# A decoder's last layer norm, done tile by tile

## The edit

TensorE does tile 0 of chunks 14 and 15 first, then tile 1 of both. VectorE norms tile by tile: add, statistics, then 1/sqrt from ScalarE's Sqrt, a reciprocal and one Newton step. Tile 0 is scaled and shifted by its mean on ScalarE, multiplied by the gain row and added to the bias row on GpSimd; tile 1 stays on VectorE. ScalarE runs one Sqrt on a spare column ahead. Each tile is stored when it is done. The first five norms are as before.

```diff
             def ffn_out(n):
                 b, g = divmod(n, NG)
                 pe.wait_ge(s_job_done, JOB[("h", n)] + 1)
...
+                if n == 2 * NG - 2:
+                    ffn_tile(n, 0)
+                elif n == 2 * NG - 1:
+                    ffn_tile(n, 0)
+                    for m in (n - 1, n):
+                        ffn_tile(m, 1)
+                else:
+                    for t in range(TB):
+                        ffn_tile(n, t)
...
+            def last_roots(k):
+                act.activation(root[:, TB:TB + 1], ident[:, 0:1], ACT.Sqrt)
+                for t in range(TB):
+                    act.wait_ge(s_last, t * (LAST_OPS + 1) + 1)
+                    act.activation(root[:, t:t + 1], ve[:, t:t + 1], ACT.Sqrt, scale=-2.0).then_inc(s_sqrt, 1)
+                    if t == 0:
+                        act.wait_ge(s_last, LAST_OPS + 1)
+                        y = X[ln_batch(k)][:, 0, :]
+                        act.activation(y, y, ACT.Identity, bias=shift[:, 0:1], scale=rs[:, 0:1]).then_inc(s_normed, 1)
...
-            def center_last(k):
-                y = X[ln_batch(k)][:, 1, :]
...
-                pool.tensor_scalar(y, y, mv[:, 1, 0:1], None, ALU.subtract).then_inc(s_less_mean, 1)
-                pool.wait_ge(s_less_mean, 1)
-                pool.tensor_tensor(y, y, ln_row(k, 1), ALU.mult).then_inc(s_center, 1)
...
+            def finish_first_tile(k):
+                y = X[ln_batch(k)][:, 0, :]
+                wait_rows(pool, SA + k // 2)
+                pool.wait_ge(s_normed, 1)
+                pool.tensor_tensor(y, y, ln_row(k, 1), ALU.mult).then_inc(s_last_gain, 1)
+                pool.wait_ge(s_last_gain, 1)
+                pool.tensor_tensor(y, y, ln_row(k, 2), ALU.add).then_inc(s_last_shift, 1)
...
+            def last_norm(k):
+                wait_rows(dve, SA + k // 2)
+                dve.wait_ge(s_fin, TB * k)
+                for t in range(TB):
+                    y = X[ln_batch(k)][:, t, :]
+                    add_ffn(ln_batch(k), t)
+                    dve.bn_stats(stats[:, t, :], y).then_inc(s_bn, 1)
+                    dve.wait_ge(s_bn, TB * k + t + 1)
+                    dve.bn_aggr(mv[:, t, :], stats[:, t, :]).then_inc(s_stats, 1)
+                    dve.wait_ge(s_stats, k + t + 1)
+                    chain = chain_on(dve, s_last, t * (LAST_OPS + 1))
+                    v, r, h = ve[:, t:t + 1], rs[:, t:t + 1], ntmp[:, t:t + 1]
+                    chain(dve.tensor_scalar(v, mv[:, t, 1:2], LN_EPS, -0.5, ALU.add, ALU.mult))
+                    if t == TB - 1:
+                        dve.scalar_tensor_tensor(out=y, in0=y, scalar=mv[:, t, 0:1], in1=ln_row(k, 1),
+                                                 op0=ALU.subtract, op1=ALU.mult).then_inc(s_center, 1)
+                    dve.wait_ge(s_sqrt, t + 1)
+                    chain(dve.reciprocal(r, root[:, t:t + 1]))
+                    chain(dve.scalar_tensor_tensor(out=h, in0=r, scalar=r, in1=v, op0=ALU.mult, op1=ALU.mult))
+                    chain(dve.scalar_tensor_tensor(out=r, in0=h, scalar=1.5, in1=r, op0=ALU.add, op1=ALU.mult))
+                    if t == 0:
+                        dve.scalar_tensor_tensor(out=shift[:, 0:1], in0=mv[:, 0, 0:1], scalar=-1.0, in1=r,
+                                                 op0=ALU.mult, op1=ALU.mult).then_inc(s_last, 1)
+                dve.wait_ge(s_center, k + 1)
+                dve.scalar_tensor_tensor(out=y, in0=y, scalar=r, in1=ln_row(k, 2),
+                                         op0=ALU.mult, op1=ALU.add).then_inc(s_fin, 1)
```

More of the change, by code:

```diff
@@ L245 @@
 DVE_LO = {entry(token)[1] for token in PLAN.split() if token[0] == "*"}
-LN_DVE = 5
+LN_LAST = 5
+LAST_OPS = 4
 def lo_count(name):
@@ L272, in matmul3, with rsqrt_ops @@
     return mm
-def rsqrt_ops(eng, v, r, t, chain, fused):
+def rsqrt_ops(eng, v, r, t, chain):
     chain(eng.tensor_scalar(r.bitcast(I32), v.bitcast(I32), -0.5, RSQRT_SEED, ALU.mult, ALU.add))
@@ L284, in rsqrt_ops @@
         chain(eng.tensor_tensor(t, t, v, ALU.mult))
[L285 to L289, removed]
+        chain(eng.tensor_scalar(t, t, 1.5, None, ALU.add))
+        chain(eng.tensor_tensor(r, r, t, ALU.mult))
 def chain_on(eng, s, base):
@@ L356, in decoder @@
         ve = sb("ve", [P, TB])
+        root = sb("root", [P, TB + 1])
+        shift = sb("shift", [P, 1])
         rs = sb("rs", [P, TB])
@@ L414, in decoder @@
         s_center = sem("s_center")
-        s_less_mean = sem("s_less_mean")
+        s_normed = sem("s_normed")
+        s_last = sem("s_last")
+        s_sqrt = sem("s_sqrt")
+        s_last_gain = sem("s_last_gain")
+        s_last_shift = sem("s_last_shift")
         s_fin = sem("s_fin")
@@ L618, in _ @@
                     for t in range(TB):
-                        sp.wait_ge(s_fin, TB * e[2] + t + 1)
+                        if e[2] < LN_LAST:
+                            sp.wait_ge(s_fin, TB * e[2] + t + 1)
+                        elif t == 0:
+                            sp.wait_ge(s_last_shift, 1)
+                        else:
+                            sp.wait_ge(s_fin, TB * e[2] + 1)
                         sp.dma_start(out_v[b, :, t], X[b][:, t, :]).then_inc(s_store, 16)
@@ L701, in job, with ffn_tile @@
                 mm.then_inc(s_job, 1)
+            def ffn_tile(n, t):
+                b, g = divmod(n, NG)
+                wt = weights(("w2", g))
+                for c in range(CU):
+                    mm = matmul3(pe, y_ps[b][t][:, :], [s[:, c, t * P:(t + 1) * P] for s in hidden_parts(n)],
+                                 [s[:, c, :] for s in wt], g == 0 and c == 0, g == NG - 1 and c == CU - 1)
+                mm.then_inc(s_y, 1)
             def ffn_out(n):
@@ L906, in _ @@
                     unit_output(e[1])
+                elif e == ("ln", "rsqrt", LN_LAST):
+                    last_roots(e[2])
         def piece_lo(eng, p, done):
@@ L932, in wait_rows @@
             eng.wait_ge(s_rows[n % 2], 16 * (n // 2 + 1))
[L934 to L940, removed]
         @block.gpsimd
@@ L952, in inverse_rms @@
                 pool.wait_ge(s_sumsq, b + 1)
-                rsqrt_ops(pool, sumsq[:, b, :], rstd[:, b, :], rtmp[:, b, :], chain_on(pool, s_rms, b * RSQRT_OPS),
-                          fused=False)
+                rsqrt_ops(pool, sumsq[:, b, :], rstd[:, b, :], rtmp[:, b, :], chain_on(pool, s_rms, b * RSQRT_OPS))
             def residual(layer, b):
@@ L980, in zero, with ln_rsqrt @@
                 pool.memset(v_part(part, 8 + buf).bitcast(F32), 0.0).then_inc(s_zero, 1)
-            def center_last(k):
-                y = X[ln_batch(k)][:, 1, :]
+            def ln_rsqrt(k):
+                chain = chain_on(pool, s_ln, k * LN_OPS)
+                pool.wait_ge(s_stats, k + 1)
+                wait_from(pool, s_fin, TB * k)
+                chain(pool.tensor_scalar(ve[:, :], mv[:, :, 1], LN_EPS, None, ALU.add))
+                rsqrt_ops(pool, ve[:, :], rs[:, :], ntmp[:, :], chain)
+                pool.sem_inc(s_rs, 1)
+            def finish_first_tile(k):
+                y = X[ln_batch(k)][:, 0, :]
                 wait_rows(pool, SA + k // 2)
-                pool.wait_ge(s_stats, k + TB)
-                pool.tensor_scalar(y, y, mv[:, 1, 0:1], None, ALU.subtract).then_inc(s_less_mean, 1)
-                pool.wait_ge(s_less_mean, 1)
-                pool.tensor_tensor(y, y, ln_row(k, 1), ALU.mult).then_inc(s_center, 1)
+                pool.wait_ge(s_normed, 1)
+                pool.tensor_tensor(y, y, ln_row(k, 1), ALU.mult).then_inc(s_last_gain, 1)
+                pool.wait_ge(s_last_gain, 1)
+                pool.tensor_tensor(y, y, ln_row(k, 2), ALU.add).then_inc(s_last_shift, 1)
             p = 0
@@ L1004, in _ @@
                     zero(e[1], e[2])
[L1005 to L1008, removed]
+                elif e[0] == "ln" and e[1] == "rsqrt":
+                    if e[2] == LN_LAST:
+                        finish_first_tile(e[2])
+                    else:
+                        ln_rsqrt(e[2])
         @block.vector
@@ L1117, in unit_output, with add_ffn @@
                 ins.then_inc(s_o, 1)
+            def add_ffn(b, t):
+                dve.wait_ge(s_y, TB * ((b + 1) * NG - 1) + t + 1 if b == 0 else TB * (2 * NG - 1 + t))
+                dve.tensor_tensor(X[b][:, t, :], X[b][:, t, :], y_ps[b][t][:, :], ALU.add).then_inc(s_yadd, 1)
+                dve.wait_ge(s_yadd, TB * b + t + 1)
             def ln_stats(k):
@@ L1124, in ln_stats @@
                     dve.wait_ge(s_res, 4 + b + 1)
+                if k == LN_LAST:
+                    last_norm(k)
+                    return
                 for t in range(TB):
@@ L1128, in ln_stats @@
                     else:
-                        dve.wait_ge(s_y, TB * ((b + 1) * NG - 1) + t + 1)
-                        dve.tensor_tensor(X[b][:, t, :], X[b][:, t, :], y_ps[b][t][:, :], ALU.add).then_inc(s_yadd, 1)
-                        dve.wait_ge(s_yadd, TB * b + t + 1)
```

(15 more changed lines are left out.)

## The computation

```python
def _layernorm(x, g, b):
    mu = jnp.mean(x, axis=-1, keepdims=True)
    var = jnp.mean(jnp.square(x - mu), axis=-1, keepdims=True)
    return (x - mu) * jax.lax.rsqrt(var + LN_EPS) * g + b
...
t2 = _linear(jax.nn.relu(_linear(x, ffn_w1, ffn_b1)), ffn_w2, ffn_b2)
return _layernorm(x + t2, ln3_g, ln3_b)
```

## Where the time went without the edit

| | |
|---|---|
| time, median of 3 runs | 464.63 us (464.32 to 465.52) |
| profiled execution | 464.92 us, span 463.1 us on the slowest core |
| spans of the cores | 458.9 to 463.1 us |
| PE busy | 438.3 us (95%) |
| DVE, ACT, POOL busy | 304.0, 283.6, 128.1 us |
| chain that ended last | PE 87%, DMA 4%, DVE 3%, ACT 2% |

### Its profile

One profiled execution on the slowest core, in us unless ns is written; L12 is line 12 of the kernel. 1 busy time (PEld: TensorE's weight loads), 2 busy tenths in 40 slices (PEclk: granted clock), 3 DMA queues, 4 the chain that ended last, 5 costly groups with the idle time before them and its releaser, 6 DMA issues.

```text
span 463.1 us, 9202 instructions; the slowest of 8 cores (458.9 to 463.1 us)
## 1 busy us (share of the span) xinstructions
PE 438.3 (95%) x3288; PEld 419.1 (90%) x3288; DVE 304.0 (66%) x704; ACT 283.6 (61%) x721; POOL 128.1 (28%) x165
## 2 busy tenths in 40 slices
PE   5789999999999999999999999999999999999990
PEld 5689999999999999998999998999989989898980
DVE  2368656675666867778789668878998666251226
ACT  3338775566666857677868766887698663322220
POOL 3232240002204063320653322252363224040002
PEclk9789999999999999999999999999999999999996
DMA  8987973876536263616281548037443460000001
GB/s 203 274 232 186 259 204 105 223 183 205 138 92 173 75 180 97 173 58 171 70 223 51 140 111 218 1 79 196 108 144 92 140 225 1 0 1 0 36 11 46
DMA packets 25197, 59.34 MB, mean 128 GB/s; under 512 B 3776, under 2 KB 4544, under 8 KB 25152
## 3 DMA queue, kind: packets, MB, share of 16 engines
q1 hardware_dynamic: 25152, 58.76, 46.7%
HBM read 32.53 MB, written 1.05 MB: 72 GB/s over the span
## 4 chain that ended last, share of the span: by engine, by line
PE 87%; DMA 4%; DVE 3%; ACT 2%; SPq 1%; issue 1%; DVEq 0%; ACTq 0%
PE job L271 47%; PE out L271 13%; PE probsT L627 9%; PE scores L271 5%; PE probsT L271 4%; PE scores L738 3%; PE job L627 3%; DMA rows_sb<-in_acts 2%; DMA pack<-nat 2%; PE scores L735 2%; PE scores L736 1%; SPq L608 1%; ACT probs L870 1%; ACT nat L827 0%; ACT region L808 0%
## 5 line engine op out<-in xcount | busy, mean ns | idle before, releaser
L271 PE MATMUL job<-region,ring 128*128 128x256 f32 x960 | 129.3, 289 | 5.5 <-DVE ring L922 3.2
L271 PEld LDWEIGHTS job<-region,ring 128*128 128x128 f32 x960 | 122.0, 195 | 6.5 <-DVE ring L922 3.4
L271 PE MATMUL out<-pT_hi,region 128*128 128x256 f32 x384 | 85.9, 289 | 0.0
L879 ACT ACTIVATE pT_hi<-probsT 128x512 fp32r<-128x512 f32 x96 | 57.6, 603 | 38.8 <-PE probsT L627 29.1
L922 POOL TENSOR_TENSOR ring<-stage,ring 128x1024 fp32r<-128x1024 f32 x23 | 55.0, 2402 | 92.1 <-ACT ring L810 92.1
L1104 DVE TENSOR_TENSOR pT_lo<-probsT,pT_hi 128x512 fp32r<-128x512 f32 x96 | 65.6, 685 | 22.0 <-ACT pT_hi L879 21.3
L870 ACT ACTIVATE probs<-scores,neg_max 128x256 f32<-128x256 f32 x128 | 59.9, 481 | 12.3 <-DVE neg_max L1091 12.2
L271 PEld LDWEIGHTS out<-pT_hi,region 128*128 128x128 f32 x384 | 65.5, 189 | 0.5
L627 PE MATMUL probsT<-ident,probs 128*128 128x128 f32 x384 | 57.0, 272 | 0.6 <-DVE pT_lo L1104 0.5
L271 PE MATMUL job<-ring,region 128*128 128x256 f32 x384 | 51.9, 290 | 3.1 <-DVE ring L922 3.1
L271 PE MATMUL out<-pT_lo,region 128*128 128x256 f32 x192 | 54.0, 281 | 0.0
(11 more groups left out here) (133 smaller groups left out, 737.7 us busy)
## 6 DMA issues: line engine op xcount, KB each, us to landing
stage<-in_w SPq DMA_DIRECT2D x46, 512.0 KB, 4.4
pack<-nat SPq DMA_DIRECT2D x128, 128.0 KB, 2.4
pack<-nat SPq DMA_DIRECT2D x32, 256.0 KB, 4.7
stage<-in_acts SPq DMA_DIRECT2D x5, 512.0 KB, 5.8
rows_sb<-in_rows SPq DMA_DIRECT2D x3, 768.0 KB, 7.0
x<-in_x SPq DMA_DIRECT2D x2, 512.0 KB, 9.2
rows_sb<-in_w SPq DMA_DIRECT2D x2, 512.0 KB, 13.3
out<-x SPq DMA_DIRECT2D x4, 256.0 KB, 2.0
```

The lines of the kernel that those rows point to most:

```text
L271: mm = pe.matmul(out, lhs[a], rhs[b], start=first and n == 0, stop=last and n == 2)
L879: act.activation(pT[0][:, g % 2, :, :], two(probsT_ps[g % 2]), ACT.Copy).then_inc(s_pT_hi, 1)
```

## Measured

The kernel needs nearly the same time, 0.47% less.

| | before | after |
|---|---|---|
| time, median of 6 runs | 464.69 us (464.21 to 465.52) | 462.66 us (461.33 to 463.21) |
| ratio | | 0.9953, 95% interval 0.9936 to 0.9969 |
| span of the slowest core in the profile | 463.1 us | 461.1 us |
| DVE, ACT, POOL busy | 304.0, 283.6, 128.1 us | 302.8, 286.3, 127.8 us |

The kernel became faster by about 2.0 us, 0.3 to 0.6%. Counted so, the eight cores of one profile agree within 0.2 us.

The account below looks back on a forecast made before the run. One chain bounds the end: TensorE's last FFN products, the second batch's last norm on VectorE, its stores. +1.5 - 2.3 = -0.8 us, without hold-ups about -2.1, weighed to -1.0: 463.6 us, range 462.4 to 464.9.

Parts of the forecast that it names:

- GpSimd's hold-ups: After the second tile's statistics, GpSimd's passes stop VectorE's two-operand instructions: 1.4 us; without them the sum was about -2.1 us.
- The largest chance, 0.53: Whole kernel: time within 0.3% of before, chance 0.53; faster by over 0.3% had 0.39, slower 0.08.
- The reordering gains little by itself.: TensorE's last two chunks: it waits from 447.5 to about 448.8 us, first tile complete hardly earlier, near 450.5.
- the second tile's statistics 1.5 us later: Last norm on VectorE: first tile's work fills 450.5 to about 453.6, second tile's statistics at about 455.2, not 453.69.
- GpSimd's two passes over the first tile: Second tile's rest on VectorE: about 2.2 us undisturbed, plus 1.4 us for these passes, 3.6 us in all.
- The strongest way to end slower: Each GpSimd pass takes 1.9 us and VectorE waits out both: scaling ends near 460.0, giving 465.1 us; slower had 0.08.
- VectorE's end was to come 0.8 us earlier: End of VectorE's last scaling: +1.5 us for later statistics, -2.3 us for the shorter rest, sum -0.8 us.
- The stores' 3.5 us after it stay.: From the end of VectorE's last scaling to the kernel's end: the stores take 3.5 us, unchanged.

## Review

### Why the prediction had the direction right and forecast half the gain

The kernel went from 464.69 to 462.66 us (ratio 0.9953). Its tail, from the start of VectorE's low part of the last hidden tile to the end of the span, went from 15.1 to 12.9 us, and two things of about equal size make that up.

The first is the shorter root of the last norm, which brings the end of VectorE's last scaling 1.15 us forward, from 11.57 to 10.42 us after that start. With the shorter root alone put into the old kernel, and nothing else of the change, the last scaling ended at 10.4 us too, and the ratio was 0.9955 (0.9930 to 0.9981). With the old root put back into the changed kernel the last scaling ended at 12.95 us, and the ratio was 1.0010 (0.9984 to 1.0035). Going tile by tile adds nothing on top of the shorter root, and with the old one it costs VectorE 1.4 us, because the old root is then paid twice in series.

The second is that the last store lands 1.05 us sooner after the last scaling. The trace has 16 signals for the landing of a store. In the old kernel 15 of them come as early as in the changed kernel, and the sixteenth 1.0 to 1.1 us behind them, on all eight cores; there a packet of 8 KB of program code runs on the DMA queues among the last pieces of the store. In the changed kernel, and in each of five variants of the two kernels, no code packet falls there and no signal is late. This rests on the traces, and no run moved the packet alone. Nothing in the change aimed at it, so this half of the gain was luck.

The forecast was 463.6 us, with a range of 462.4 to 464.9 that holds the measured time near its lower end. The forecast's sum comes to that end only without GpSimd's hold-ups (-2.1 us); the hold-ups came, and the time got there by the landing, so that the range held was in part luck too. The largest chance, 0.53, stood on a change within 0.3%, and that did not come: the ratio makes it 0.47%.

Point by point:

- "The reordering gains little by itself." Right. TensorE waits 1.06 us for the last hidden tile's low part (forecast 1.3), and the first add starts 2.54 us after that part's start, in the old kernel 2.56. With TensorE's old order put back alone the ratio was 0.9951, the same as with the new order.
- Working through the first tile first makes the second tile's statistics 1.5 us later. Right: 1.35 us, 7.05 instead of 5.70 us after the start of the low part.
- GpSimd's two passes over the first tile stop VectorE's two-operand instructions and cost 1.4 us. Right in kind, somewhat large: without the passes (which leaves out that tile's gain and bias) VectorE's last scaling ended 9.33 instead of 10.42 us after the low part's start, 1.1 us. The Trainium skill says so in "SBUF — State Buffer", section "Who interferes with whom": a VectorE instruction with two inputs in SBUF contends with a GpSimd instruction that reads SBUF, and whoever comes second waits until the other is done. The traces agree for GpSimd's passes with two inputs: the same 128x1 product took 0.22 us alone and 1.03 us behind a pass over 512 columns. They do not show it for a pass with one input: in the old kernel three small two-operand instructions of VectorE took 0.16 us each, from 455.15 to 455.70, while the row of GpSimd's subtraction of a column runs until 455.78; here the measurement decides.
- The strongest way to end slower, two passes of 1.9 us and VectorE waiting out both, did not come: the passes took 1.26 and 1.59 us.
- All in all VectorE's end was to come 0.8 us earlier. It came 1.15 us earlier, by the smaller delay and the smaller hold-ups above.
- "The stores' 3.5 us after it stay." This is the step that failed. The rest after the last scaling fell from 3.5 to 2.5 us on every core. The forecast took this time as a constant, but about 1 us of the old one was the one late landing signal: after the last issue SyncE waited 2.8 us for the data before, and 1.8 us after. Counted with 2.5 us, the forecast's own sum would have been -1.8 us, against the 2.0 us measured.

How far the two stores stand apart does not explain it. In the old kernel the issues start 0.66 us apart, and 15 of the 16 signals are on time. When the first store of the changed kernel was held back until the second tile was scaled, and nothing else changed, the rest was 3.2 us and the ratio 0.9973 (0.9953 to 0.9994), but by another way: 0.5 us of the added 0.8 us is that the last store's issue had to stand behind the first one's, which it does not in the old kernel.

The forecast did not ask which part of the change carries the gain. The old chain from the variance to the first scaling took 3.89 us, with 1.20 us in one small instruction behind a GpSimd pass; with the short root it takes 1.48 us in the old kernel. That saves 2.4 us, of which GpSimd gives only a part through: in the old form with the short root VectorE waits 1.15 us for GpSimd's centering of the second tile, in the changed form 1.1 us for GpSimd's passes over the first. Both forms end their last scaling at 10.4 us after the low part's start, and neither has a code packet among its last stores, so both gain the same 2.2 us.

ScalarE's Sqrt costs a table load of 1.28 us, which ran while VectorE made the last low part and TensorE its last products; it appears in no wait. The Trainium skill, "ScalarE: Activation LUTs", section "What ACT_TABLE_LOAD costs", gives about 1283 ns for the load, as the trace shows.

### What to carry to other kernels

At the end of a kernel, shorten the serial chain of small instructions before splitting the work around it: here each cost about 0.2 us, and a function of ScalarE with one correcting step replaced a chain of eleven. A split by tiles puts such a chain into the path once per tile, so here it only broke even when the chain was short. Keep GpSimd's two-input passes away from VectorE's last two-operand instructions, which cost 1.1 us here. Do not carry the time from the last result to the end over from the old kernel as a constant: look at each landing of the last store and at what ran beside it, and before a gain is put down to a change, ask whether each part of it was one that the change could cause.

### What the runs showed of the hardware that was not expected

One packet of program code among the last pieces of a store goes with a late end. In the old kernel an 8 KB packet of the instruction queue starts 1.72 to 1.76 us before the end of the span on all eight cores, and one of the last store's 16 landing signals comes 1.0 to 1.1 us behind the other 15; from its issue to its landing this store takes 3.0 to 3.1 us. In the six other kernels no such packet falls among the last two stores on any core, and with the issues 1.0 to 2.9 us apart the last store takes 2.0 to 2.2 us. Where in that one part of the store the microsecond goes, and what sets the moment of the code load, was not isolated and stays open.

Two stores of 256 KB that SyncE issues directly one after the other end 0.8 us later than with the first one issued 1.0 us ahead: 0.5 us until the second is issued, 0.3 us until it lands. With 1.0, 1.9, 2.4 or 2.9 us between the issues the rest after the last scaling was 2.4 to 2.6 us in every case, so more distance brought nothing further.

The hold-up between VectorE and GpSimd works both ways. In the old kernel with the short root GpSimd's multiplication by the gain row took 1.75 us while VectorE scaled the first tile, instead of 1.26 us.
